# One queue for all transfers against three: weights on SyncE, attention blocks on ScalarE, the rest on GpSimd

## The diff under test

- Weight blocks alone are issued by SyncE. The first block is loaded in two halves.
- The blocks of q, k and v are issued by ScalarE, at places in its own loop: the next k block after the scores are copied out, the next q block after the last one is rearranged, the next v block after the attended values are copied out. ScalarE also issues the first four blocks of x, the first in two halves.
- All else is issued by GpSimd: the stores of the sums and of q, k, v, the later blocks of x, the constants, the rows of x for the layer norm, the low-rank operands, the output. The reload of x is no longer all at step 0 of phase 11: one quarter is at phase 9, one at phase 10, the four pieces of the first quarter at phase 12.
- The first step is split and multiplied in two halves.
- TensorE waits for the constants ahead of the first transposition that uses one, not ahead of the first matmul.

```diff
+            def load_first():
+                for c in range(2):
+                    sync.dma_start(out=raw(0, 0)[:, c * 512:(c + 1) * 512],
+                                   in_=d_w[MQ][0, 0, 0, 0][:, c * 512:(c + 1) * 512]
+                                   ).then_inc(S["raw0" if c else "raw_first"], 16)
+
+            load_first()
+            for w in range(1, 4):
+                load_raws(w)
+            for t in range(NPAIR):
+                if t + 4 < NPAIR:
+                    load_raws(t + 4)
+        @block.gpsimd
+        def _(pool):
             def store_sum(w):
                 f, s = w // 4, w % 4
                 dst = (d_t1 if prod(f) == P5 else d_t2)[f // NPH][f % 2, s]
-                sync.wait_ge(S["w_sum"], pre[w])
-                sync.dma_start(out=dst, in_=raw(w, 1)).then_inc(
+                pool.wait_ge(S["w_sum"], pre[w])
+                pool.dma_start(out=dst, in_=raw(w, 1)).then_inc(
                     S[f"tst{raw_no[w, 1] % NRAW}"], 16)
...
-            def load_x(m):
-
-                for p in range(4):
-                    sync.wait_ge(S["s_lo"], ((m - 1) * 7 + P7) * 4 + p + 1)
-                    sync.dma_start(out=xq(0, 0, p), in_=d_x[0][:, p * 1024:(p + 1) * 1024]
-                                   ).then_inc(S[f"x11_{p}"], 16)
-                sync.dma_start(out=xq(0, 1), in_=d_x[1]).then_inc(S["x12"], 16)
-                sync.dma_start(out=xq(1, 0), in_=d_x[2]).then_inc(S["x21"], 16)
...
+            def load_x11(m, p):
+                pool.wait_ge(S["s_lo"], ((m - 1) * 7 + P7) * 4 + p + 1)
+                pool.dma_start(out=xq(0, 0, p), in_=d_x[0][:, p * 1024:(p + 1) * 1024]
+                               ).then_inc(S[f"x11_again_{p}"], 16)
+
+            def load_x12(m):
+                pool.wait_ge(S["s_lo"], ((m - 1) * 7 + P3) * 4 + 4)
+                pool.dma_start(out=xq(0, 1), in_=d_x[1]).then_inc(S["x12"], 16)
+
+            def load_x21(m):
+                pool.wait_ge(S["s_lo"], ((m - 1) * 7 + P5) * 4 + 4)
+                pool.wait_ge(S["s2_sum"], (m - 1) * 4 + 4)
+                pool.dma_start(out=xq(1, 0), in_=d_x[2]).then_inc(S["x21"], 16)
...
-                if m in (MQ, MK) and (ph, s) == (11, 0):
-                    load_x(m + 1)
-
-                if m == MV and (ph, s) == (0, 0):
-                    load_qk(0)
-                if m == MV and ph < 8 and s in (2, 3):
-                    b = 2 * ph + s - 1
-                    if b < 16:
-                        load_qk(b)
...
+                if m in (MQ, MK) and (ph, s) == (9, 2):
+                    load_x21(m + 1)
+                if m in (MQ, MK) and (ph, s) == (10, 2):
+                    load_x12(m + 1)
+                if m in (MQ, MK) and (ph, s) == (12, 0):
+                    for p in range(4):
+                        load_x11(m + 1, p)
...
             def to_features(n, ib):
 
+                if n == 0:
+                    pe.wait_ge(S["const_ld"], 48)
...
-            pe.wait_ge(S["const_ld"], 48)
-            for t in range(NPAIR):
...
+            pe.wait_ge(S["w_lo_first"], 1)
+            pe.wait_ge(S["s_lo_first"], 1)
+            for j in range(4):
+                first_unit(0, j)
+            pe.wait_ge(S["w_lo"], 1)
+            pe.wait_ge(S["s_lo"], 1)
+            for j in range(4):
+                inst = first_unit(1, j)
+            inst.then_inc(S["mm"], 1)
+            for t in range(1, NPAIR):
...
+            def load_k(b):
+                if b:
+                    act.wait_ge(S["score"], b)
+                if b % 8 == 0:
+                    for ph in ((2, 3, 8, 9) if b == 0 else (10, 11, 12, 13)):
+                        z = piece(MK, ph)[0]
+                        act.wait_ge(S[f"pst{z}{ph % 2}"], 16 * piece_count[MK, ph])
+                act.dma_start(out=KT.rearrange("p (g t) -> p g t", g=4),
+                              in_=d_qk[MK][:, :, b * 256:(b + 1) * 256]
+                              .rearrange("g p t -> p g t")).then_inc(S["k_ld"], 16)
...
                 if m == MV and ph < 8 and s in (0, 2):
-                    arrange_q(2 * ph + s // 2)
+                    b = 2 * ph + s // 2
+                    arrange_q(b)
+                    if b + 1 < 16:
+                        load_q(b + 1)
...
                     if at in SC_AT:
-                        take_scores(SC_AT.index(at), ib + (2 if u == 11 else 0))
+                        b = SC_AT.index(at)
+                        take_scores(b, ib + (2 if u == 11 else 0))
+                        if b + 1 < 16:
+                            load_k(b + 1)
                     if at in AV_AT:
                         b = AV_AT.index(at)
                         if b + 1 < 16:
                             fill(b + 1)
                         take_attended(b, ib + (2 if u == 8 else 0))
+                        if (b + 2) % 8 > 1:
+                            load_v(b + 2)
```

More of the change, by code:

```diff
@@ L191, in build_nc @@
                   "lb_diff", "bias_ld"]
-                 + [f"x11_{p}" for p in range(4)] + [f"raw{k}" for k in range(NRAW)]
+                 + [f"x11_{p}" for p in range(4)] + [f"x11_again_{p}" for p in range(4)] + [f"raw{k}" for k in range(NRAW)]
                  + [f"tst{k}" for k in range(NRAW)]
                  + [f"pst{z}{q}" for z in range(4) for q in range(2)]
+                 + ["raw_first", "x_first", "s_hi_first", "s_lo_first", "w_hi_first",
+                    "w_lo_first"]
                  + ["vt0", "vt1"] + [f"out{k}" for k in range(8)])
@@ L282, in store_piece @@
                 q = ph % 2
-                sync.wait_ge(S["ev_dve"], evicted_dve(m * NPH + ph))
+                pool.wait_ge(S["ev_dve"], evicted_dve(m * NPH + ph))
                 if m < MV:
@@ L291, in store_piece @@
                     src = acc(z, q).rearrange("p (b e) -> p b e", b=4)
-                sync.dma_start(out=dst, in_=src).then_inc(S[f"pst{z}{q}"], 16)
-            def load_x(m):
-                for p in range(4):
-                    sync.wait_ge(S["s_lo"], ((m - 1) * 7 + P7) * 4 + p + 1)
-                    sync.dma_start(out=xq(0, 0, p), in_=d_x[0][:, p * 1024:(p + 1) * 1024]
-                                   ).then_inc(S[f"x11_{p}"], 16)
-                sync.dma_start(out=xq(0, 1), in_=d_x[1]).then_inc(S["x12"], 16)
-                sync.dma_start(out=xq(1, 0), in_=d_x[2]).then_inc(S["x21"], 16)
@@ L303, in load_qk @@
[L303 to L329, removed]
+                pool.dma_start(out=dst, in_=src).then_inc(S[f"pst{z}{q}"], 16)
@@ L331, in load_xrows @@
             def load_xrows(n):
                 if n == 0:
-                    sync.wait_ge(S["av_mm"], 16)
+                    pool.wait_ge(S["av_mm"], 16)
                 elif n != 4:
-                    sync.wait_ge(S["ln_std"], n)
+                    pool.wait_ge(S["ln_std"], n)
                 else:
-                    sync.wait_ge(S["lt_mm"], 4)
-                sync.dma_start(out=XT[n // 4], in_=d_xr[n * 128:(n + 1) * 128, :]
+                    pool.wait_ge(S["lt_mm"], 4)
+                pool.dma_start(out=XT[n // 4], in_=d_xr[n * 128:(n + 1) * 128, :]
@@ L342, in store_rows @@
                 z = zone(MF)[2] if n < 4 else zone(MF)[0]
-                sync.wait_ge(S["ln_nrm"], 8 + n + 1)
-                sync.dma_start(out=d_out[n * 128:(n + 1) * 128, :].rearrange(
+                pool.wait_ge(S["ln_nrm"], 8 + n + 1)
+                pool.dma_start(out=d_out[n * 128:(n + 1) * 128, :].rearrange(
                     "p (a e) -> p a e", a=4), in_=rows(z, n % 4)).then_inc(S[f"out{n}"], 16)
[L347 to L356, removed]
+            pool.wait_ge(S["w_lo"], 2)
+            pool.dma_start(out=xq(0, 1), in_=d_x[1]).then_inc(S["x12"], 16)
+            pool.wait_ge(S["x12"], 16)
+            pool.dma_start(out=xq(1, 1), in_=d_x[3]).then_inc(S["x22"], 16)
+            pool.dma_start(out=xq(1, 0), in_=d_x[2]).then_inc(S["x21"], 16)
+            pool.dma_start(out=I128[:], in_=d_i128[:]).then_inc(S["const_ld"], 16)
+            pool.dma_start(out=MSK[:], in_=d_msk[:]).then_inc(S["const_ld"], 16)
+            pool.dma_start(out=RB[:], in_=d_rb[:]).then_inc(S["const_ld"], 16)
             for t in range(NPAIR):
@@ L360, in _ @@
                 m, ph = f // NPH, f % NPH
-                if t + 4 < NPAIR:
-                    load_raws(t + 4)
                 if t + 2 < NPAIR and prod((t + 2) // 4) in STORED:
@@ L397, in _ @@
                 if m == MO and (ph, s) == (13, 1):
-                    sync.wait_ge(S["ln_std"], 4)
-                    sync.dma_start(out=LARW, in_=d_larw[:]).then_inc(S["la_ld"], 16)
+                    pool.wait_ge(S["ln_std"], 4)
+                    pool.dma_start(out=LARW, in_=d_larw[:]).then_inc(S["la_ld"], 16)
                 if m == MF and (ph, s) == (0, 0):
-                    sync.dma_start(out=LB_L0, in_=d_lb[:, 0:1024]).then_inc(S["lb0_ld"], 16)
+                    pool.dma_start(out=LB_L0, in_=d_lb[:, 0:1024]).then_inc(S["lb0_ld"], 16)
```

(102 more changed lines are left out.)

## The computation

```python
q = (x @ Wq.T).reshape(B, S, Hh, D)          # k, v the same; Hh = 16, D = 128
scores = jnp.einsum('bshd,bsgd->bshg', q, k) / math.sqrt(D)
attn = jax.nn.softmax(scores, axis=-1)
out = jnp.einsum('bshg,bsgd->bshd', attn, v).reshape(B, S, E)
return out @ Wo.T
...
result = jnp.einsum('bsd,od->bso', x, base_w) + base_b
...   # logits, softmax, top 2 of 8, normalised: gate
mid = jnp.einsum('nd,edr->ner', xf, lora_A)
mid = mid * gate[:, :, None]
lora_out = jnp.einsum('ner,erd->nd', mid, lora_B)
return result + SCALING * lora_out.reshape(b, s, d_out)
...
x = _layernorm(x + _L0_attn_ref(x, L0_attn_Wq, L0_attn_Wk, L0_attn_Wv, L0_attn_Wo), axis=-1)
x = _layernorm(x + _L0_ffn_ref(x, L0_ffn_base_w, ...), axis=-1)
```

## The kernel as it stood

| what | before |
|---|---|
| median of 5 executions (lowest, highest) | 1910.16 us (1906.57, 1990.61) |
| the profiled execution, slowest core | 1931.63 us |
| its span in the trace (core 3) | 1930.1 us |
| spans of the 8 cores | 1885.4 to 1930.1 us |
| mean granted TensorE clock, core 3 / core 0 | 0.945 / 0.966 of full speed |
| TensorE matmuls busy | 1721.2 us (89%) |
| VectorE busy | 1070.6 us (55%) |
| ScalarE busy | 595.2 us (31%) |
| moved by DMA | 365.94 MB, 190 GB/s on the mean |

### Its profile

How to read it: one execution, slowest core, us unless ns; L and a number is a source line. 1 busy time by engine, 2 the same in 40 slices (tenths; PEclk the granted TensorE clock), 3 DMA queues, 4 the chain that set the end, 5 groups by cost and what they waited for, 6 DMA issues and landing times.

```text
span 1930.1 us, 21560 instructions; the slowest of 8 cores (1885.4 to 1930.1 us)
## 1 busy us (share of the span) xinstructions
PE 1721.2 (89%) x7688; PEld 1417.6 (73%) x7688; DVE 1070.6 (55%) x1006; ACT 595.2 (31%) x680; POOL 0.2 (0%) x4
## 2 busy tenths in 40 slices
PE   1998996999999699877798899999986999999994
PEld 1877785887778588756676788887865887887773
DVE  1366664636666554556565432276665544766675
ACT  1322222232222235323322435332233353222332
POOL 0000000000000000000000000000000000000000
PEclk9999998999999899988898988899988999999997
DMA  8258658635865874577736744378444532675462
GB/s 263 98 165 251 228 174 284 217 122 180 267 218 188 269 246 168 187 230 218 249 99 191 233 143 131 102 240 259 147 150 168 188 133 77 223 229 170 148 223 109
DMA packets 124312, 365.94 MB, mean 190 GB/s; under 512 B 10416, under 2 KB 43312, under 8 KB 119984
## 3 DMA queue, kind: packets, MB, share of 16 engines
q1 hardware_dynamic: 124208, 364.57, 58.4%
HBM read 289.03 MB, written 75.50 MB: 189 GB/s over the span
## 4 chain that ended last, share of the span: by engine, by line
PE 63%; DMA 22%; DVE 6%; issue 3%; ACT 2%; SPq 2%; DVEq 1%; ACTq 0%
PE PS L432 57%; DMA t<-WR 11%; DVE WH L789 2%; DMA MISC<-k_rows 2%; DMA WR<-wk 2%; DMA MISC<-v_rows 2%; PE PS L450 2%; DMA WR<-wq 2%; DMA RB<-rb 2%; PE PS L478 2%; PE PS L441 2%; DVE AC L802 1%; PE PS L506 1%; DMA MISC<-xrows 1%; ACT WH L590 1%
## 5 line engine op out<-in xcount | busy, mean ns | idle before, releaser
L432 PE MATMUL PS<-WH,SR 128*128 128x512 f32 x4032 | 968.0, 401 | 32.2 <-DVE WH L789 32.2
L432 PEld LDWEIGHTS PS<-WH,SR 128*128 128x128 f32 x4032 | 778.6, 194 | 200.2 <-issue 40.7
L432 PE MATMUL PS<-SR,WH 128*128 128x512 f32 x2688 | 623.9, 394 | 87.1 <-DVE WH L789 47.5
L789 DVE TENSOR_TENSOR WH<-WR,WH 128x1024 fp32r<-128x1024 f32 x280 | 342.2, 1222 | 616.4 <-ACT WH L590 616.4
L432 PEld LDWEIGHTS PS<-SR,WH 128*128 128x128 f32 x2688 | 508.9, 190 | 201.7 <-issue 95.7
L590 ACT CAST WH<-WR 128x1024 fp32r<-128x1024 f32 x280 | 294.0, 1051 | 955.9 <-PE PS L432 871.2
L784 DVE TENSOR_TENSOR WR<-WR 128x1024 f32<-128x1024 f32 x160 | 195.0, 1219 | 157.2 <-DMA WR<-wq 59.7
L856 DVE TENSOR_TENSOR SR<-XR,SR 128x1024 fp32r<-128x1024 f32 x140 | 170.6, 1219 | 25.7 <-ACT SR L613 25.5
L802 DVE TENSOR_TENSOR AC<-PS,AC 128x2048 f32<-128x2048 f32 x80 | 180.9, 2282 | 5.3 <-PE PS L506 5.3
L613 ACT CAST SR<-XR 128x1024 fp32r<-128x1024 f32 x140 | 146.8, 1049 | 74.1 <-DVE XR L841 73.4
L441 PE MATMUL PS<-MISC 128*128 128x128 f32 x256 | 38.4, 313 | 43.0 <-DMA MISC<-k_rows 42.9
(11 more groups left out here) (78 smaller groups left out, 343.0 us busy)
## 6 DMA issues: line engine op xcount, KB each, us to landing
t<-WR SPq DMA_DIRECT2D x80, 512.0 KB, 6.1
WR<-t SPq DMA_DIRECT2D x80, 512.0 KB, 5.5
WR<-wq SPq DMA_DIRECT2D x72, 512.0 KB, 5.2
WR<-wk SPq DMA_DIRECT2D x72, 512.0 KB, 5.0
WR<-wv SPq DMA_DIRECT2D x72, 512.0 KB, 5.7
WR<-wo SPq DMA_DIRECT2D x72, 512.0 KB, 5.3
WR<-bw SPq DMA_DIRECT2D x72, 512.0 KB, 5.1
XR<-xq SPq DMA_DIRECT2D x7, 2048.0 KB, 22.9
```

Of the source, the lines that this page charges most:

```text
L432: inst = pe.matmul(out, stat, mov, start=(first and c == 0 and n == 0), stop=(last and c == 1 and n == 2))
L789: dve.tensor_sub(wslot(w, 1).bitcast(F32R), raw(w, n_raws(w) - 1), wslot(w, 0).bitcast(F32R)).then_inc(S["w_lo"], 1)
```

## Timing with the edit

Run time went down by 5.6%.

The changed kernel takes 1811.27 us (median of 6 executions, lowest 1798.01), the kernel before beside it 1913.04 us: the ratio is 0.9439, with a 95% interval of 0.9395 to 0.9484, or about 107 us less. In some executions of either kernel one die of the chip ran at a lower clock and took longer; the medians hold them and the ratios leave them out, so by the ratio the changed kernel stands at 0.9439 times 1913, or 1806 us.

What follows compares the result with a forecast made beforehand. TensorE was taken to set the pace, busy for 1721 of 1930 us. Gains of 29 + 28 + 5 + 25 + 5 = 92 us plus 8 for the clock gave 1910 - 100 = 1810 us, range 1765 to 1868.

Steps and rivals of the forecast that it cites:

- The start: First matmul, released at 39.40 by the last constant, would come near 10 us: 29 us gained.
- Split weights: Waits for split weights, 79.7 us: about 28 us back from moving x reloads, only 5 from moving stores of sums.
- The k and v blocks: Waits of 42.9 and 16.0 us: 25 and 5 back, ScalarE issuing k right after copying the scores out.
- The clock: Granted clock, 0.945 on this core, may rise a little where the stalls go: 8 us added.
- The way to the other side: Stores from GpSimd land some 3 us later, TensorE loses 1.5 us per stored sum: about 1930 us; slower 0.05.

## Afterwards

### Why the prediction was right, and where it was not

The forecast was 1810 us, and the kernel took 1811 by the median, 1806 by the ratio. The direction and the mechanism were right: TensorE set the pace, and the kernel gained what left its idle time. That the total is so close is luck, as most of its terms missed. The forecast took 92 us out of TensorE's waits and 8 us for the clock, 100 in all. The waits fell by 113 us on the median core, the matmuls of cores with a like clock took 18 us less, and the end of the kernel, which was in no term, took 7.7 us more: 123 us. The time fell by about 107 us. It is that of the slowest core, whose clock is its own matter in either kernel: in the profiled executions that was core 3 before, at 0.945, with matmuls busy for 1721.2 us, and core 0 of the changed kernel, at 0.967, with 1698.6 us, where core 3 at 0.985 had 1674.2. The sum over typical cores and the time need not agree.

The main cause of the gain is that TensorE no longer waits for transfers that stood behind others in SyncE's queue, and for constants that it did not need yet: its waits fell from 178.7 to 66.0 us on the median core, 113 us. By what it waited for, each the median of the 8 cores:

| TensorE waits for | before | only the constants' wait moved | changed |
|---|---|---|---|
| the start | 40.0 us | 14.3 us | 12.4 us |
| split weights, later | 74.3 us | 77.6 us | 36.1 us |
| k blocks | 43.1 us | 42.0 us | 5.2 us |
| v blocks | 13.9 us | 11.8 us | 3.1 us |
| all else | 3.2 us | 3.2 us | 8.5 us |

Four runs share the gain out. With the wait for the constants alone moved, the kernel before lost 30 us of waits and was 1.1% faster, 21 us (9 to 33). With the q, k and v blocks put back on SyncE the changed kernel had 26 us more of waits and took about 29 us longer. With the reload of x put back on SyncE, all at one place, it had 18 us more of waits, and with the stores of the sums put back 10 us more; what these two are worth in time is not resolved. The last three are 54 us of the 83 between the kernel with the constants' wait moved and the changed one. What is left, 29 us, lies for about half in the waits for split weights (41.5 us less in all, of which the reload and the stores give back 18 and 9.5) and for the rest in k and v blocks and the start. It is open: parts that no run undid may hold it (the stores of q, k and v on GpSimd, the first blocks of x on ScalarE, the halves), or the parts cover for each other in one queue.

Step by step:

- **The start, forecast 29 us.** The forecast held the wait for the last constant to be the bound, and it was; but it put the first matmul near 10 us, and it came at 13.3 us on core 3, whose waits the forecast was worked out from, so the term was 26 us. The step that failed is the time for that first half block: on core 0, whose first matmul came at 13.3 us too, it landed 8.6 us after its issue, with more than 3 MB behind it on the two queues, and the load of ScalarE's function table and four small instructions still follow. With whole blocks, one queue, and only the wait moved, the first matmul came at 14.3 us on the median core, and at 12.4 in the changed kernel: halves and the second queue brought about 2 us.
- **Split weights: 28 us for the reload of x, and 5 for the stores of the sums.** The mechanism was right and the sum of the two too small: on core 3 these waits fell from 79.7 to 34.7 us, 45 and not 33. With the reload put back on SyncE two waits of 16.7 and 17.7 us returned on core 0, and 18 us on the median core, less than 28, since in the changed kernel too a weight block beside the reload takes 15 us to land, and part of that is waited for (up to 4.7 us). The queue and the spreading over more steps were undone together there, so how much is due to each is not shown. The stores of the sums were forecast as nearly worthless, because a buffer is reloaded only after its store has landed; with them back on SyncE the waits were 10 us longer, twice the term.
- **The k and v blocks, forecast 25 and 5 us.** Too small. The step that failed is that ScalarE would issue a k block only after it had copied the scores out, so that a 7 us landing would not fit ahead of the next scores. The trace has the issue 0.14 us after the first of four copies begins, and k blocks land in 5.7 us (median of core 3) where it was 7.4. The k waits fell from 42.9 to 3.6 us on that core, the v waits from 16.0 to 0.8: 54 us and not 30.
- **The clock, forecast 8 us.** Too small. On a core with the usual clock of each kernel matmuls are busy for 1692.6 us at 0.965 before and 1674.2 us at 0.985 after: 18 us. The stalls take the clock with them: with the reload of x put back on SyncE it was 0.50 in a wait of 16.7 us and took part of the next 8 us to return. Of the 114.3 us between these two cores (1885.4 less 1771.1) the waits are 103.3 (164.8 less 61.5), the busy time 18.4, and the end takes 7.7 back.
- **The end, in no term.** The last four stores of the output went out about 4.9 us apart from GpSimd, and the end of the kernel took 35.2 us where it took 27.5. With the output stored by SyncE it took 27.5 us again and the ratio was 0.9355, though its interval overlaps that of the changed kernel.
- **The way to the other side.** The forecast feared that stores from GpSimd would land some 3 us later than SyncE's and cost 1.5 us at each of 80 stored sums. No run shows such a delay: the 80 stores landed in 4.7 us from GpSimd and in 6.1 from SyncE before (medians of core 0). GpSimd's price was at the output instead.

What moved the time is not the cost of an issue: that is 0.33 to 0.48 us for a weight block on SyncE, 0.37 us for a k block on ScalarE and 0.53 us for a stored sum on GpSimd. It is what the issuer waits for ahead of the issue. With the k block back on SyncE, SyncE waited for a weight buffer until 783.8 us, issued two weight blocks and a q block, and only then the k block, for which TensorE stood 12.9 us. The Trainium skill, "DMA: Bandwidth & Descriptors", section "Issuing engines are not separate DMA queues", says that issuing from several engines only saves the sequencer's time to start the transfer, usually small beside the transfer itself; here the measurement decides against taking that for the whole gain.

A weight block landed in 15 us beside 2 MB of x from another queue, and in 26 us behind 6 MB of x in its own. The Trainium skill, same page, section "Queues, rings and completion order", says that each DMA engine goes round the queues that have work; the trace agrees with that rule, but the two amounts differ, so this is no test of it.

### What to carry to other kernels

List, for each transfer that an engine waits for, what stands ahead of it in its issuer's program, waits included: a block with a short deadline belongs on the engine that learns first that its buffer is free. A wait at the top of a program should name only what the first instruction reads; moving one such line was worth 1.1% here. And look at the end for itself: a queue that is good in the middle of a kernel may send the last stores out more slowly than they become ready.

### What was not expected of the hardware

- ScalarE's DMA issue overtakes ScalarE's own work: the issue of a k block left 0.14 us after the first of the four copies ahead of it in the program had begun. Both waited for the same scores.
- GpSimd issued the last four stores of the output, 1 MB each, about 4.9 us apart, though their rows were ready 1.5 us apart. They landed in 4.8 us (median), so each left about when the one before it had landed. It issued four loads of 512 KB within 2.40 us elsewhere. So it is no fixed price of an issue. VectorE's work did not hold them up: its last instruction began at 1784.0 us and took 1.35, and the last three issues came after it. The stores go in pieces of 2 KB; whether the number of pieces is the reason was not tried.
- A wait costs twice, and not only a long one. In the wait of 16.7 us with the reload of x back on SyncE TensorE's clock was down at 0.50, and 25 matmuls took 7.07 us after it, where 37 took 8.00 before it. After a wait of 4.7 us in the changed kernel the clock was 0.50 for the next 3.1 us (7 matmuls), and after one of 3.46 us, with the stores of the sums back on SyncE, 0.61 for the next 4.4 us. That last kernel has a mean clock of 0.985 on this core all the same, with 42 waits for split weights and none above 3.7 us: a mean, or slices of 45 us, hide the short dips.
- In the profiled execution of the changed kernel cores 0 and 1 had a mean clock of 0.967 and 0.966 and the other six 0.981 to 0.985, with the same program. From 660 to 740 us core 0 was held at 0.81 without any stall in that time, core 3 at 1.00. These runs do not show why.
